# Attention denominators as row sums on ScalarE, folded into the exponent; causal mask added by VectorE; feed-forward of tile 1 in another place

### What does this kernel compute?

```python
h = (emb[x] @ W + b) * sqrt(512)
n = layernorm(h)                                # no learned scale
q = n @ Wq  (16 heads of 32);  k, v = n @ Wk, n @ Wv  (4 heads of 32, each shared by 4 query heads)
w = softmax(q k^T / sqrt(32) + mask)            # mask: +1 where j <= i, -inf where j > i
h = h + (w v) @ Wo
n = layernorm(h)
vecs[a, r] = A[a, r, :] . n                     # 64 experts of rank 16
route = top-4 of |vecs[a]|, each with weight 1/4
h = h + n @ W.T + bias + sum_a route[a] * B[a] @ (sum_a route[a] vecs[a])
```

### What does the change do?

- `maximum` takes negated scores (the query projection has its sign turned) and writes them, masked, to SBUF (`masked`, two buffers) instead of back to PSUM.
- ScalarE follows each of the 16 heads with two exponentials, 128x128 and 128x256, that add up their row (`row_sum`); after the last one it takes the logarithm, and VectorE subtracts: `lse` = maximum + log of the sum goes the way that the maximum went, so that the second exponential is the finished probability.
- The matmuls with ones and the division go. `o_hi` and `o_lo` read PSUM.
- In `scores_t` the bf16 mask matmuls go; VectorE adds the mask in PSUM (`hide_later`), two adds of 128x256 and one of 128x512 in each step c, between the product and the exponential.
- In TensorE's queue, base parts and `delta_chunk` 0 and 1 of tile 1 now stand before `max_turn`, chunks 2 to 4 behind it (0 to 3 before), chunk 5 and 6 among the `scores_t` steps, and only chunk 7 at the end (5 to 7 before).

```diff
+                    mm = nc.scalar.activation(part, part, ACT.Exp, bias=neg_max[:, t, col:col + 1], scale=-1.0,
+                                              accum_out=den[:, t, col:col + 1])
+                mm.then_inc(den_ready, 1)
+
+            def log_sums(b):
+                after(act, den_ready, b, HEADS, HEADS)
+                nc.scalar.activation(den[:, :, :], den[:, :, :], ACT.Ln).then_inc(ln_ready, 1)
+
             def m_hi(b):
                 after(act, mt_done, b, 1, 1)
-                nc.scalar.mul(m_rows_h[:, :], ps_vec[0:TT * HEADS, 0, 0:P], -1.0).then_inc(mh_ready, 1)
+                nc.scalar.copy(m_rows_h[:, :], ps_vec[0:TT * HEADS, 0, 0:P]).then_inc(mh_ready, 1)
             def exps(b, c):
                 after(act, pv_done, b, KV, c - 1)
                 for i in range(2):
-                    after(act, st_done, b, 3 * KV, 3 * c + i + 1)
+                    after(act, hidden, b, 3 * KV, 3 * c + i + 1)
                     nc.scalar.activation(prob0[:, c % 2, 2 * i:2 * i + 2, :].rearrange("p g q -> p (g q)"),
-                                         ps_pair[:, i, :], ACT.Exp, bias=ones[:, 0:1]).then_inc(exp_ready, 1)
-                after(act, st_done, b, 3 * KV, 3 * c + 3)
+                                         ps_pair[:, i, :], ACT.Exp, bias=1.0, scale=-1.0).then_inc(exp_ready, 1)
+                after(act, hidden, b, 3 * KV, 3 * c + 3)
                 nc.scalar.activation(prob1[:, c % 2, :, :].rearrange("p g q -> p (g q)"), ps_small[:, :], ACT.Exp,
-                                     bias=ones[:, 0:1]).then_inc(exp_ready, 1)
+                                     bias=1.0, scale=-1.0).then_inc(exp_ready, 1)
             def o_hi(b, c):
-                after(act, o_ready, b, KV, c + 1)
-                nc.scalar.copy(ot_h[:, c, :], o_t[:, c % 2, :]).then_inc(oth_ready, 1)
+                after(act, pv_done, b, KV, c + 1)
+                nc.scalar.copy(ot_h[:, c, :], ps_vec[:, 2 - c % 2, 0:S]).then_inc(oth_ready, 1)
             def x_hi(f, t):
...
@@ -559,11 +543,33 @@
                     square(f, 0, 0)
                     square(f, 0, 1)
                     square(f, 1, 1)
+                if b is not None:
+                    for i in range(4):
+                        row_sum(b, i)
+                if f is not None:
                     square(f, 1, 0)
+                if b is not None:
+                    row_sum(b, 4)
+                    row_sum(b, 5)
+                if f is not None:
                     ut_hi(f, 0, 0)
+                if b is not None:
+                    row_sum(b, 6)
+                if f is not None:
                     ut_hi(f, 0, 1)
-                if n is not None:
-                    h0_out(n)
+                if b is not None:
+                    row_sum(b, 7)
+                if n is not None:
+                    h0_out(n, 0)
+                if b is not None:
+                    for i in range(8, 12):
+                        row_sum(b, i)
+                if n is not None:
+                    h0_out(n, 1)
+                if b is not None:
+                    for i in range(12, HEADS):
+                        row_sum(b, i)
+                    log_sums(b)
                 if f is not None:
                     ut_hi(f, 1, 0)
                 if b is not None:
@@ -576,11 +582,11 @@
                 if b is not None:
                     exps(b, 0)
                     exps(b, 1)
+                if n is not None:
+                    e2_hi(n)
+                if b is not None:
                     exps(b, 2)
                     o_hi(b, 0)
-                if n is not None:
-                    e2_hi(n)
-                if b is not None:
                     exps(b, 3)
                     o_hi(b, 1)
                 if f is None:
@@ -599,6 +605,7 @@
...
-                                               scale=1.0, scalar=-LARGEST, op0=ALU.add, op1=ALU.max,
-                                               accum_out=row_max[:, 1, col:col + 1]).then_inc(max_ready, 1)
+                after_apart(dve, den_ready, b, HEADS, n - 1)
+                nc.vector.tensor_tensor_reduce(out=masked[:, n % 2, 0:P], in0=ps_pair[:, n % 2, 0:P], in1=mask[:, P:S],
+                                               scale=1.0, scalar=LARGEST, op0=ALU.add, op1=ALU.min,
+                                               accum_out=neg_max[:, 0, col:col + 1])
+                nc.vector.tensor_tensor_reduce(out=masked[:, n % 2, P:P + S], in0=ps_pair[:, n % 2, S:2 * S],
+                                               in1=mask[:, :], scale=1.0, scalar=LARGEST, op0=ALU.add, op1=ALU.min,
+                                               accum_out=neg_max[:, 1, col:col + 1]).then_inc(max_ready, 1)
+
+            def log_sum_exp(b):
+                after(dve, ln_ready, b, 1, 1)
+                nc.vector.tensor_tensor(lse[:, :, :], den[:, :, :], neg_max[:, :, :],
+                                        ALU.subtract).then_inc(lse_ready, 1)
             def m_lo(b):
                 after(dve, mh_ready, b, 1, 1)
-                nc.vector.scalar_tensor_tensor(out=m_rows_l[:, :], in0=ps_vec[0:TT * HEADS, 0, 0:P], scalar=-1.0,
-                                               in1=m_rows_h[:, :].bitcast(F32), op0=ALU.mult,
-                                               op1=ALU.subtract).then_inc(ml_ready, 1)
-
-            def normalise(b, c):
-                od = ps_vec[:, 2 - c % 2, :]
-                after(dve, pv_done, b, KV, c + 1)
-
-                after(dve, o_ready, b, KV, c)
-                nc.vector.reciprocal(rden[:, :], od[:, S:2 * S]).then_inc(rden_ready, 1)
-                if c > 0:
-                    o_lo(b, c - 1)
-
-                after(dve, otl_ready, b, KV, c - 1)
-                after(dve, rden_ready, b, KV, c + 1)
-                nc.vector.tensor_tensor(o_t[:, c % 2, :], od[:, 0:S], rden[:, :], ALU.mult).then_inc(o_ready, 1)
+                nc.vector.tensor_tensor(m_rows_l[:, :], ps_vec[0:TT * HEADS, 0, 0:P], m_rows_h[:, :].bitcast(F32),
+                                        ALU.subtract).then_inc(ml_ready, 1)
+
+            def hide_later(b, c):
+
+                for i in range(2):
+                    after(dve, st_done, b, 3 * KV, 3 * c + i + 1)
+                    diagonal = ps_pair[:, i, :].rearrange("p (g q) -> p g q", g=2)[:, :, 0:P]
+                    nc.vector.tensor_tensor(diagonal, diagonal, mask_t[:, :].unsqueeze(1).broadcast_to([P, 2, P]),
+                                            ALU.add).then_inc(hidden, 1)
+                after(dve, st_done, b, 3 * KV, 3 * c + 3)
+                diagonal = ps_small[:, :].rearrange("p (g q) -> p g q", g=GROUP)
+                nc.vector.tensor_tensor(diagonal, diagonal, mask_t[:, :].unsqueeze(1).broadcast_to([P, GROUP, P]),
+                                        ALU.add).then_inc(hidden, 1)
             def o_lo(b, c):
                 after(dve, oth_ready, b, KV, c + 1)
-                nc.vector.tensor_tensor(ot_l[:, c, :], o_t[:, c % 2, :], ot_h[:, c, :].bitcast(F32),
+                nc.vector.tensor_tensor(ot_l[:, c, :], ps_vec[:, 2 - c % 2, 0:S], ot_h[:, c, :].bitcast(F32),
                                         ALU.subtract).then_inc(otl_ready, 1)
             def residual(b, t):
@@ -823,6 +835,7 @@
                 if b is not None:
                     for i in range(12, HEADS):
                         maximum(b, i)
+                    log_sum_exp(b)
                 if f is not None:
                     ut_lo(f, 1, 0)
                 if b is not None:
@@ -834,16 +847,19 @@
                     split(3)
                 if n is not None:
                     norm_stats(n)
+                if b is not None:
+                    hide_later(b, 0)
+                if n is not None:
                     e_scale(n)
                 if b is not None:
-                    normalise(b, 0)
-                    normalise(b, 1)
+                    hide_later(b, 1)
                 if n is not None:
                     e2_lo(n)
                 if b is not None:
-                    normalise(b, 2)
-                    normalise(b, 3)
-                    o_lo(b, KV - 1)
+                    hide_later(b, 2)
+                    hide_later(b, 3)
+                    for c in range(KV):
+                        o_lo(b, c)
                 if f is None:
                     split(4)
                 if b is not None:
@@ -872,6 +888,7 @@
...
             def max_turn(b, n):
-                after(pe, max_ready, b, HEADS, HEADS)
+                after(pe, lse_ready, b, 1, 1)
                 if n is not None:
                     after(pe, h0_ready, n, TT, TT)
-                nc.tensor.transpose(ps_vec[0:TT * HEADS, 0, 0:P], row_max[:, :, :].rearrange("p t h -> p (t h)"),
+                nc.tensor.transpose(ps_vec[0:TT * HEADS, 0, 0:P], lse[:, :, :].rearrange("p t h -> p (t h)"),
...
```

(110 more changed lines are left out.)

17 lines of the change are left out of this document (4 added, 13 removed).

### Where does the old version spend its time?

How to read it: one execution, slowest core, us unless ns; L and a number is a source line. 1 busy time by engine, 2 the same in 40 slices (tenths; PEclk the granted TensorE clock), 3 DMA queues, 4 the chain that set the end, 5 groups by cost and what they waited for, 6 DMA issues and landing times.

```text
span 1005.5 us, 18480 instructions
## 1 busy us (share of the span) xinstructions
PE 944.2 (94%) x6164; PEld 702.5 (70%) x6164; DVE 737.1 (73%) x1942; ACT 326.1 (32%) x603; POOL 183.7 (18%) x226
## 2 busy tenths in 40 slices
PE   4578999999999999999999999999999999999997
PEld 1447777676777767677776767777676777767666
DVE  3578878677786867778686777868677786867663
ACT  1363242433224243322424333252433315242311
POOL 2011211122111122211112221111222111122011
PEclk9678999999999999999999999999999999999999
DMA  5442113030210303021030302103030210303000
GB/s 166 98 157 64 28 24 81 6 89 15 64 37 17 85 4 89 15 62 38 15 86 6 89 15 59 41 12 84 10 89 15 57 43 10 82 15 90 13 11 21
DMA packets 36449, 50.28 MB, mean 50 GB/s; under 512 B 8032, under 2 KB 16224, under 8 KB 36428
## 3 DMA queue, kind: packets, MB, share of 16 engines
q1 hardware_dynamic: 35340, 48.70, 19.4%
q0 software_dynamic: 1088, 1.31, 0.7%
HBM read 9.60 MB, written 8.39 MB: 18 GB/s over the span
## 4 chain that ended last, share of the span: by engine, by line
PE 70%; DVE 16%; POOL 5%; issue 5%; ACT 2%; SPq 1%; DMA 1%; POOLq 0%; DVEq 0%; ACTq 0%
PE ps_acc L1138 15%; PE ps_vec L1094 11%; PE ps_vec L1046 8%; PE ps_pair L1058 6%; PE ps_acc L1107 6%; PE ps_pair L986 5%; PE ps_pair L1009 3%; DVE shared_a L718 3%; DVE v_sum L763 3%; PE ps_vec L917 3%; POOL shared_a L429 3%; DVE stats L712 2%; PE ps_turn L1072 2%; DVE shared_b L710 2%; POOL rstd L417 2%
## 5 line engine op out<-in xcount | busy, mean ns | idle before, releaser
L692 DVE RECIPROCAL rden<-ps_vec 128x256 f32<-128x256 f32 x64 | 112.5, 1757 | 74.5 <-PE ps_vec L1046 71.0
L986 PE MATMUL ps_pair<-k_stack,q_stack 96*128 96x256 f32 x512 | 111.5, 307 | 12.9 <-DVE row_max L677 6.6
L986 PEld LDWEIGHTS ps_pair<-k_stack,q_stack 96*128 96x128 f32 x512 | 89.2, 196 | 46.0 <-DVE row_max L677 24.4
L429 POOL TENSOR_TENSOR shared_a<-route,v_sum 128x1024 f32<-128x1024 f32 x32 | 61.9, 1934 | 316.9 <-DVE v_sum L763 316.9
L677 DVE CUSTOM_DVE_ANT_0 ps_pair<-ps_pair,mask 128x256 f32<-128x256 f32 x256 | 118.9, 464 | 0.0
L1138 PE MATMUL ps_acc<-bt_h,ut_h 128*128 128x512 f32 x256 | 107.4, 420 | 0.1
L515 ACT ACTIVATE prob<-ps_pair,mask 128x512 f32<-128x512 f32 x128 | 81.2, 684 | 81.1 <-PE ps_pair L1012 80.4
L1094 PE MATMUL ps_vec<-at_h,xt_h 128*128 128x512 f32 x256 | 105.9, 414 | 1.2 <-DVE xt_l L723 1.2
L1094 PE MATMUL ps_vec<-at_l,xt_h 128*128 128x512 f32 x256 | 102.0, 398 | 0.0
L1094 PE MATMUL ps_vec<-at_h,xt_l 128*128 128x512 f32 x256 | 101.8, 398 | 0.0
L1138 PE MATMUL ps_acc<-bt_l,ut_h 128*128 128x512 f32 x256 | 101.1, 395 | 0.0
(11 more groups left out here) (155 smaller groups left out, 2047.3 us busy)
## 6 DMA issues: line engine op xcount, KB each, us to landing
q_stack<-q_h SPq DMA_DIRECT2D x128, 128.0 KB, 2.4
q_stack<-q_l SPq DMA_DIRECT2D x64, 128.0 KB, 2.4
out<-shared_a SPq DMA_DIRECT2D x32, 256.0 KB, 2.0
k_stack<-k_h SPq DMA_DIRECT2D x128, 32.0 KB, 1.9
shared_a<-a_t SPq DMA_DIRECT2D x2, 1024.0 KB, 5.2
k_stack<-k_l SPq DMA_DIRECT2D x64, 32.0 KB, 1.9
shared_a<-b_t SPq DMA_DIRECT2D x2, 1024.0 KB, 5.2
shared_b<-w_q SPq DMA_DIRECT2D x1, 1024.0 KB, 5.5
```

The lines of the kernel that those rows point to most:

```text
L429: nc.gpsimd.tensor_tensor(u[:, :].rearrange("p (a r) -> p a r", r=R), route[:, :].unsqueeze(2).broadcast_to([P, NA, R]), v_sum[:, :].unsqu ...
L692: nc.vector.reciprocal(rden[:, :], od[:, S:2 * S]).then_inc(rden_ready, 1)
L986: mm = nc.tensor.matmul(ps_pair[:, n % 2, t * S:(t + 1) * S], q_stack[0:QSTACK, t, g, c, :], k_stack[0:QSTACK, c, :], start=True, stop=True)
```

### How long did it take before?

| | |
|---|---|
| time, median of 3 | 1006.28 us |
| span of the profiled execution | 1005.5 us |
| busy PE (matmul) / DVE / ACT / POOL | 944.2 (94%) / 737.1 (73%) / 326.1 (32%) / 183.7 (18%) us |
| granted TensorE clock, 40 slices | 0.9 or more in all but slices 2 to 4 (0.6, 0.7, 0.8) |
| chain that ended last | PE 70%, DVE 16%, POOL 5%, issue 5%, ACT 2% |
| period of the loop: `out_chunk` x12 starts at 429.47 and at 488.24 us | 58.77 us |
| `rden` reciprocal (L692), 128x256 | x64, mean 1757 ns |
| second multiply of `normalise` (L698), 128x256 | mean 417 ns |
| ScalarE copy to `ut_h` (L546), 128x512 | mean 586 to 588 ns |

### What happened to the run time?

The kernel now needs 8.9% more time.

The changed kernel takes 1096.1 us (median of 4, 1093.5 to 1096.6) beside 1006.36 us (median of 4) before: ratio 1.0891, 95% interval 1.0874 to 1.0908. It is 90 us slower, and the forecast of 1042 us with a range to 1078 us was too low.

The account below looks back on a forecast made before the run. TensorE nearly full, but one serial chain bounds each iteration: gain 1.1 us, loss 3.8 us, net +2.7 us in each of 15 iterations, +40 us: 1042 us, range 1000 to 1078; slower 0.76, faster 0.19.

Parts of the forecast that it names:

- the serial chain up to the first transposed score: From score through maximum and rows to `scores_t`: row sums and the rows' later landing lose 3.8 us per iteration.
- the row sum: On ScalarE, added to the chain: 0.8 us per head, 13 us per iteration; `ut_h` queues behind six, about 1.1 us delay.
- the tail behind the last maximum: Two row sums, logarithm, subtraction, then `ut_hi`, `ut_lo`, delta 0 and 1 before `max_turn`: rows ready near 478, landed near 480.4.
- The gain from the exponentials' stretch: From first `scores_t` to `out_chunk`: 11.6 us becomes near 10.5, held by 12 exponentials, mask adds and `o_hi`; gain 1.1 us.
- TensorE's idling behind it: Behind the exponentials' stretch: chain through the norms unchanged, the delta chunks that filled it gone, so TensorE idles; no loss priced.
- The round of the rows: Before the first `scores_t`: only three delta chunks (2.1 us) cover a round of 3.3 us; part of the 3.8 us loss.
- the removed TensorE work: Mask matmuls and half of `values`: 4.8 us per iteration, 77 us in 16 iterations if TensorE alone set the time; it does not.

### Why was the prediction wrong?

All figures are per iteration where nothing else is said. "The first transposed score" is the first product of `scores_t`; VectorE's reduction to `v_sum` comes 9.3 us before it in the kernel before.

- **Main cause.** The row sums stand on the chain that orders an iteration. 32 exponentials with accumulator reads per iteration took ScalarE's busy time from 326 to 539 us. Without them the changed kernel takes 1034.5 instead of 1096.1 us: 61.6 us less, where the whole loss is 90 us. They cost 1.9 us between the first score and the first delta chunk, where VectorE waits for a free buffer and the copy to `ut_h` queues behind six heads (the two were not separated), and 1.55 us between `v_sum` and the first transposed score.
- **First step that failed: the serial chain up to the first transposed score was mis-sized.** Where it would lose was forecast right. The forecast put 1.1 us up to `v_sum` and 3.8 us in all up to the first transposed score; measured are 1.8 and 5.3 us. The mis-sized terms are the row sum, put at 0.8 us per head from exponentials of another shape and an accumulator read that no row had priced, and measured at 0.91 us in the mean; and the tail behind the last maximum. The forecast had the low row ready 9.6 us after its own, later `v_sum` and landed after 2.4 us more; it was ready after 10.1 us and landed after 2.7 us more.
- **Second step that failed: no term for the clock.** The forecast took every cost at the full clock. TensorE idled 3.2 us between `v_sum` and the first transposed score and 1.3 us from there to `out_chunk`; then the granted clock fell from 1.00 to 0.52 for 3.2 us, `values(3)` took 1.44 instead of 0.79 us and the first 12 output matmuls 3.97 instead of 3.0. This happened in nine of eleven stretches of 65 us, about one iteration each. In the two others of the same execution the stretch from the first transposed score to the end of the output product and the norm behind it took 19.92 instead of 21.45 us: the fall costs 1.53 us.
- **The gain from the exponentials' stretch was put somewhat too high.** The forecast had it shrink from 11.6 to 10.5 us, a gain of 1.1. At the full clock the changed kernel takes 10.90 us, a gain of 0.7; with the fall of the clock 11.45 us. That TensorE's idling behind it costs nothing was right: at the full clock the two stretches there take 9.02 and 6.3 us, where the kernel before has 9.12 and 6.34.
- **The sum.** 5.3 us lost up to the first transposed score, less 0.7 us and 0.1 us behind it, is 4.5 us, and 1.5 us for the clock make the 6.0 us measured, where the forecast had 2.7. Without the clock's term the time would have been near 1074 us, inside the range (estimate, 15 times 4.5 us); the two failures together put it outside. The forecast's own addition is off too: 40 us on 1006.3 us are 1046 us, and not 1042.
- **The round of the rows was rightly seen as exposed.** The forecast had only three delta chunks (2.1 us) over a round of 3.3 us. With the transpose put ahead of chunks 0 and 1, which themselves wait for `ut_h` and `ut_l`, the time from `v_sum` to the first transposed score fell from 12.81 to 11.46 us, and the kernel took 1054.1 us. 1.6 us of this gain are the placement's (1.35 and, behind the first transposed score, 0.25); the rest is the clock, which then fell in one of eleven stretches of 65 us only.
- **That the removed TensorE work would not pay in full was right.** The old kernel without mask matmuls, matmuls with ones and reciprocals took 967.7 us, 38 us less and not the 77 us that 4.8 us per iteration would give; the twelve exponentials take over. With the clock full, the stretch from the first transposed score to `out_chunk` is 10.90 us in the changed kernel and 11.00 us with its mask matmuls put back in place of VectorE's adds: moving the mask neither costs nor gains anything that shows. That kernel took 1075.9 us, 20 us less, since its clock fell in none of the eleven stretches.
- **The account, by what each edit brought.** Row sums 3.6 us (1.88 and 1.55 us in the two places above, and 0.17 us ahead of the first score, not traced to a cause), placement 1.6 us, clock 1.5 us, less 0.7 us that the rest of the change gains: 6.0 us. The last term is shown by the changed kernel without row sums and with the transpose first, 995.7 us, 1.0% under before.
- **Open.** The rest of the change gains 0.7 us, where its removed work alone gave the old kernel 2.4 us. The difference lies mostly between the first transposed score and `out_chunk` (10.67 against 9.20 us), where the changed kernel has one delta chunk more and the mask adds; which of them it is was not tried. Nor is it settled what brings the clock down. The same wait of 1.11 us stands ahead of `values(2)` in iterations with the fall and without it. Moving one delta chunk of 0.7 us into that wait, with no work added or removed, left four falls in place of nine and took the kernel to 1081.0 us, in four executions within 2 us; whether it did so by filling the wait or by shifting it in time was not separated. In the changed kernel the first 12 output matmuls grew from 3.71 us at 206.94 us to 4.18 us at 724.70 us, iteration by iteration, and then took 3.00 us in two: the slow stretch slid through the iteration and then stayed out, so its place in time may count beside the wait. Without row sums the clock still fell in nine of eleven stretches of 65 us, with 1.8 us of idle time between `v_sum` and the first transposed score; with the transpose first it stayed up in ten of eleven, with 2.0 us.

### What carries over to other kernels?

Work that leaves a full engine pays only as far as the next engine's chain in that very stretch allows; price what takes its place by where it stands in the queue of the engine that gets it, here a copy behind six heads and a logarithm behind the last. A row that makes a round through two engines and a DMA should start as early as its data allow, with the filler work behind it and not ahead. And a wait next to dense matmuls can cost more than its length if the granted clock falls after it (here 1.5 us more, in nine of eleven stretches of 65 us): look at the clock by window, over many iterations, and try filler in the wait.

### What was not expected of the hardware?

- An exponential with an accumulator output is two instructions on ScalarE: 396 ns (128x128) or 495 ns (128x256) and a read of 187 ns, overlapping so that a head's two exponentials take 0.87 to 0.96 us from start to start.
- VectorE's masked reduction over 128x256 takes 420 ns now that it writes SBUF and took 464 ns when it wrote back to PSUM; its accumulator read takes 83 instead of 141 ns. It also takes a minimum now and took a maximum; which of the two differences counts was not tried.
- The second exponentials, 128x512, became shorter: 605 ns in place of 684 ns. Their bias is a constant in the instruction now and was a column of SBUF before. The Trainium skill, "ScalarE: Activation LUTs", "What ACT_TABLE_LOAD costs", states that each such pointer adds about 93 ns; the trace has 79 ns.
- Exponential and logarithm cost no table switch: the trace has one table load of 1.3 us in the whole program, and the logarithm starts within 0.04 us of the end of the last accumulator read.
- TensorE's clock fell from 1.00 to 0.52 in nine of eleven stretches of 65 us of a loop in which TensorE was 86% busy by the page; in the kernel before, 94% busy, it did not fall between 200 and 915 us.
